# Audio blocks on one core: factor of LN1 spread by a transpose, residual added in PSUM, rounding by exponent bits

## The chip, the cores and the metric

The kernel runs on one core of one Trainium2 chip. The metric is the device time in microseconds (us) of one execution, from the first to the last instruction; lower is better. The core's engines each work through their own queue: TensorE (PE, with its weight loads as PEld), VectorE (DVE), ScalarE (ACT), GpSimd (POOL) and SyncE (SP, which issues the transfers).

## The reference

The input is 16 rows of 120,000 samples. Each row becomes 1,872 frames of 256 values, and each frame a vector of 256 features:

```
h = frames(x) * hanning @ W + b                      # tokeniser
n = layernorm(h)                                     # LN1
gate_x, gate_a = sigmoid(block_linear(n)), sigmoid(block_linear(n))
a = exp(-8 * gate_a * softplus(a_param))
normed = n * gate_x * sqrt(max(1 - a*a, 1e-7))
h = h + p * cumsum(normed / p),  p = shifted cumprod(a), held above 1e-7
y = layernorm(h)                                     # LN2
y_q = mxfp4_pseudo_quant(y, delta_act)               # blocks of 32 features
h = h + y_q @ weight_q.T + bias
```

The quantiser takes the largest magnitude of each block of 32, makes a power-of-two scale from its exponent, multiplies it by `2**d` with one `d` for the whole tensor, rounds the scaled values to the eight magnitudes of FP4 and scales back.

## The kernel before

A row of 1,872 frames is worked in four units of 468 frames, a unit in four tiles of 117 frames. Up to the recurrence the data lie with features on partitions (two halves of 128) and frames along the free dimension; from LN2 on a tile has 117 frames on partitions and 256 features along the free dimension. PE turns one layout into the other with transposes (`turn_h2`).

The program runs over steps. In a step, row r is in stage 1 (audio, projection, LN1), row r-1 in stage 2 (gates and the recurrence) and row r-2 in stage 3 (LN2, quantiser, feed-forward). The order of every queue is written out by hand: each engine's `body(step)` goes over `q` = 0 to 3 and does one unit of each stage in a fixed order, so an instruction that waits holds up all that is behind it on its engine. Semaphores carry the dependences. Units of stage 3 lag the audio by 8 (`TURN`), 9 (`ROUND`) and 10 (`FFN`) units.

These are the pieces that the change and the prediction's steps touch, in the order in which a stage 3 unit meets them:

- PE `turn_h2` (L385): 8 transposes per unit from `resid` into PSUM (`hbank`, two buffers). It waits until the unit before the last was stored away (`out_done`) and until POOL has added the recurrence's output to `resid` (`add_residual`, L896).
- DVE `stats2` and `stats2_joined` (L777, L785, L787): mean and variance of a tile. The start of L777 marks the start of a unit.
- POOL `rstd2_of` (L903 to L907): adds epsilon, takes the power -0.5, negates the mean, multiplies the two. Each of the four waits for the one before.
- ACT `normalise2` (L563): y2, the output of LN2.
- DVE `block_exponents` (L794 to L800): largest magnitude of each block and the exponent.
- POOL `scale_down` (L913 to L915): two small products that make `scale` and `inv_scale`, then y2 times `inv_scale`, 117x1024.
- DVE `round_fp4` (L809 to L816): five passes over 117x1024; they come at the head of the next `q`.
- POOL `scale_up` (L923), PE `turn_quant` (L396), ACT `copy_quant` (L571), PE `feed_forward` (L404, L407), which adds to the same `hbank`, and ACT `output` (L581).

DVE also runs four long pieces of the recurrence of row r-1 in each step: `gated` (L761) in units 1 and 2, `running_sum` (L756) at the end of unit 1 and in unit 2, and in unit 3 `recurrence` for both halves (L767, L771). POOL has `difference` (L890) in unit 2, twice, and `add_residual` four times a step: two of them between unit 3 and unit 0. In stage 1 POOL computes LN1's factor (`rstd1_of`, L876) and writes it as four diagonal matrices (`diag`, L878), which PE multiplies by ones to spread the factor over all partitions (`spread_rstd`, L467).

## Time and profile before

| what | value |
|---|---|
| median of 3 runs | 1639.91 us (1637.3 to 1642.46) |
| profiled execution, span | 1635.9 us |
| PE busy | 1320.5 us (81%), 6408 matmuls |
| DVE busy | 1188.6 us (73%), 1608 instructions |
| ACT busy | 850.2 us (52%), 1306 instructions |
| POOL busy | 1194.8 us (73%), 756 instructions |
| mean granted TensorE clock | 0.733 |

The span is the profiled execution's own time; the median of the runs lies 4.0 us above it. An instruction counts as busy from its start to its end, also while something blocks it, so the busy time of DVE and POOL is not the time that their arithmetic needs. The granted clock is 1.00 at 2.4 GHz and 0.50 at 1.2 GHz.

### The profile page before, as it was taken

The numbers are of one execution on the slowest core, as the hardware profiler recorded it, in microseconds if no ns is written. First come the engines' busy times: TensorE is split into PE (matmuls) and PEld (weight loads), VectorE is DVE, ScalarE is ACT, GpSimd is POOL, SyncE is SP. The second block draws the span as 40 slices with busy tenths as digits, with TensorE's granted clock in tenths as the row PEclk, the third lists the DMA queues.
The fourth block names the chain that finished last, engine by engine and source line by source line (L and its number), as shares of the span: only waits on it lengthen the run. The fifth ranks groups of instructions, "written<-read, shape, count | busy, mean of one in ns | idle before, by whom it ended". The sixth has DMA issues, their size and how long they took to land.

```text
span 1635.9 us, 19533 instructions
## 1 busy us (share of the span) xinstructions
PE 1320.5 (81%) x6408; PEld 987.7 (60%) x6408; DVE 1188.6 (73%) x1608; ACT 850.2 (52%) x1306; POOL 1194.8 (73%) x756
## 2 busy tenths in 40 slices
PE   2888888897989889897888979898888988785445
PEld 2766667575666656676665766666666665653333
DVE  4157778777788787768788776887777787777753
ACT  1265554655554556546555654655555555553422
POOL 0136879777887887778788777878777787977642
PEclk9888678596867769576777967677686767767555
DMA  1000010100000010000001000000100000000001
GB/s 46 18 8 19 13 42 24 35 31 27 28 26 29 24 42 24 31 24 25 29 24 42 24 30 24 29 29 21 42 24 31 24 24 24 13 24 24 24 24 35
DMA packets 49238, 44.13 MB, mean 27 GB/s; under 512 B 3459, under 2 KB 49158, under 8 KB 49158
## 3 DMA queue, kind: packets, MB, share of 16 engines
q1 hardware_dynamic: 49158, 42.95, 8.3%
q8 instruction: 64, 1.05, 0.3%
q14 instruction: 16, 0.13, 0.0%
HBM read 12.27 MB, written 30.67 MB: 26 GB/s over the span
## 4 chain that ended last, share of the span: by engine, by line
POOL 48%; issue 29%; PE 9%; DVE 7%; ACT 4%; DMA 1%; POOLq 1%; SPq 1%; ACTq 0%; DVEq 0%
POOL rstd L904 7%; POOL var_eps L903 7%; POOL ratio L890 6%; POOL resid L896 6%; POOL inv_scale L914 5%; POOL rstd L876 5%; POOL diag L878 4%; POOL scale L913 3%; PE hbank L407 2%; ACT y L563 2%; PE work L429 2%; POOL quant L923 2%; POOL scaled L915 1%; DVE rounded L814 1%; DVE amax L794 1%
## 5 line engine op out<-in xcount | busy, mean ns | idle before, releaser
L441 PE MATMUL work<-normed,gate_w 128*128 128x468 f32 x512 | 310.8, 747 | 34.8 <-DVE var L742 34.1
L563 ACT ACTIVATE y<-hbank,shift,rstd 117x256 f32<-117x256 f32 x256 | 123.6, 563 | 284.5 <-POOL shift L907 284.4
L581 ACT ACTIVATE out_sb<-hbank,mean_out 117x256 f32<-117x256 f32 x256 | 100.3, 474 | 262.6 <-PE hbank L407 262.6
L407 PE MATMUL hbank<-f_hi,quant_t 128*117 128x256 f32 x512 | 221.2, 439 | 0.0
L794 DVE TENSOR_REDUCE amax<-y 117x32 f32<-117x1024 f32 x64 | 78.1, 1220 | 167.8 <-ACT y L563 167.8
L441 PEld LDWEIGHTS work<-normed,gate_w 128*128 128x128 f32 x512 | 114.8, 247 | 139.1 <-issue 77.6
L876 POOL TENSOR_TENSOR rstd<-var,minus_half 117x4 f32<-117x4 f32 x64 | 118.0, 1843 | 104.9 <-DVE var L742 104.9
L407 PE MATMUL hbank<-f_lo,quant_t 128*117 128x256 f32 x512 | 186.9, 372 | 0.0
L913 POOL TENSOR_TENSOR scale<-pow,quarter_col 117x32 f32<-117x32 f32 x64 | 59.2, 926 | 172.5 <-DVE inv_pow L800 172.5
L923 POOL TENSOR_TENSOR quant<-rounded,scale 117x1024 bf16<-117x1024 bf16 x64 | 122.3, 1911 | 83.5 <-DVE rounded L816 83.5
L404 PE MATMUL hbank<-bias,ones_bf 3*117 3x256 bf16 x256 | 106.8, 417 | 83.3 <-ACT quant_t L571 83.3
L407 PEld LDWEIGHTS hbank<-f_hi,quant_t 128*117 128x117 f32 x512 | 131.7, 257 | 49.2 <-issue 39.6
L915 POOL TENSOR_TENSOR scaled<-y,inv_scale 117x1024 f32<-117x1024 f32 x64 | 155.1, 2424 | 5.0
L896 POOL TENSOR_TENSOR resid<-resid,cum 128x936 f32<-128x936 f32 x64 | 148.6, 2331 | 0.0
L903 POOL TENSOR_TENSOR var_eps<-mv,eps_col 117x4 f32<-117x4 f32 x64 | 119.4, 1866 | 37.2 <-DVE mv L787 37.2
L458 PE MATMUL work<-inv_d_col,squares 128*117 128x1 f32 x1024 | 142.2, 268 | 2.7 <-issue 2.7
L458 PEld LDWEIGHTS work<-inv_d_col,squares 128*117 128x117 f32 x1024 | 139.0, 222 | 2.7 <-issue 2.6
L771 DVE TENSOR_TENSOR_SCAN cum<-ratio,gx 128x1872 f32<-128x1872 f32 x32 | 139.4, 4356 | 1.1
L407 PEld LDWEIGHTS hbank<-f_lo,quant_t 128*117 128x117 f32 x512 | 139.8, 273 | 0.0
L528 ACT ACTIVATE resid<-work,tok_bc 128x468 f32<-128x468 f32 x128 | 83.0, 648 | 107.0 <-PE work L429 105.3
L756 DVE TENSOR_TENSOR_SCAN cum<-ga,cap 128x1872 f32<-128x1872 f32 x32 | 133.9, 4183 | 2.4 <-ACT ga L541 2.1
L385 PE MATMUL hbank<-ident,resid 128*117 128x128 f32 x512 | 87.4, 326 | 53.5 <-ACT out_sb L581 31.5
(133 smaller groups left out, 3270.1 us busy)
## 6 DMA issues: line engine op xcount, KB each, us to landing
out_dram<-out_sb SPq DMA_DIRECT2D x64, 468.0 KB
raw<-x_dram SPq DMA_DIRECT2D x16, 708.0 KB
gx<-L_tok_W_dram SPq DMA_DIRECT2D x1, 256.0 KB
gx<-L_ffn_weight_dram SPq DMA_DIRECT2D x1, 256.0 KB
gate_w<-L_attn_ig_w_dram SPq DMA_DIRECT2D x8, 4.0 KB, 1.6
gate_w<-L_attn_ag_w_dram SPq DMA_DIRECT2D x8, 4.0 KB, 1.6
ident<-ident_dram SPq DMA_DIRECT2D x1, 64.0 KB
tmp_small<-hann_dram SPq DMA_DIRECT2D x1, 1.0 KB
```

What stands on the lines that cost most here:

```text
L407: last = mm(o, quant_t[:, k, t, 0:TILE], w[:, k, :], start=False, stop=(k == 1 and w is f_lo), skip_group_check=True)
L441: mm(o[:, 0:UNIT], gate_w[:, g, k, :], normed[:, row.parity, k, u * UNIT:(u + 1) * UNIT], start=True, stop=True).then_inc(signal, 1)
L458: last = mm(o[0:TILE, t:t + 1], squares[:, k, t * TILE:(t + 1) * TILE], inv_d_col[:, :], start=(k == 0), stop=(k == 1))
L563: last = f(y2[:, t, :], hbank[0:TILE, 2 * (q % 2) + t // 2, (t % 2) * D:(t % 2 + 1) * D], ACT.Identity, bias=shift2[:, t:t + 1], scale=rst ...
L756: v.tensor_tensor_scan(cum[:, k, 2:], ga[:, k, :], cap[:, k:k + 1].broadcast_to([P, FRAMES]), 0.0, ALU.add, ALU.min).then_inc(cum_done, 1)
L771: v.tensor_tensor_scan(cum[:, k, 2:], ratio[:, k, :], gx[:, k, :], 0.0, ALU.mult, ALU.add).then_inc(rec_done, 1)
L876: g.tensor_tensor(rstd1[:, :], var1[:, :], minus_half[0:TILE, :], ALU.pow).then_inc(rstd1_done, 1)
L896: g.tensor_tensor(part, part, cum[:, :, 2 + u * UNIT:2 + (u + 1) * UNIT], ALU.add).then_inc(h2_done, 1)
L903: chain(g.tensor_tensor(var_eps[:, :], mv[:, :, 1], constant(eps_col, TILES), ALU.add), row, q, 1)
L904: chain(g.tensor_tensor(rstd2[:, :], var_eps[:, :], minus_half[0:TILE, :], ALU.pow), row, q, 2)
L915: g.tensor_tensor(scaled.rearrange("p t (b c) -> p (t b) c", c=BW), y2.rearrange("p t (b c) -> p (t b) c", c=BW), per_block(inv_scale[:, : ...
L923: g.tensor_tensor(quant.rearrange("p t (b c) -> p (t b) c", c=BW), rounded.rearrange("p t (b c) -> p (t b) c", c=BW), per_block(scale[:, : ...
```

## The change

There are four edits to the loop, and some constants of the setup follow them.

1. **LN1's factor.** `diag` and its multiplication by ones go. PE transposes the column of factors, read 128 times by a broadcast, against the identity: 4 transposes per unit in place of 4 fp32 matmuls.
2. **Residual.** The recurrence writes to a buffer of its own (`rec`), and `turn_h2` transposes both `resid` and `rec` into the same place of PSUM, the second on top of the first: 16 transposes per unit in place of 8. `add_residual` goes from POOL. The second scan of the recurrence (`recurrence`) now waits until all units of the row before have been turned, which the order of DVE's queue has already asked for.
3. **Small steps of LN2 and of the scales.** Epsilon and the sign of the mean move from POOL to two small DVE instructions. The factor `2**d` is folded into LN2's variance, so that `scale` and `inv_scale` are the bare powers of two that DVE makes; POOL's two products go.
4. **Rounding and feed-forward.** The rounding step's exponent is masked with one bit less, the upper clamp moves into the addition (a scalar_tensor_tensor instead of a tensor_tensor), `magic` becomes fp32, and the last clamp does one operation instead of two. The four bias matmuls of a unit now come ahead of the 16 others.

```diff
             def turn_h2(row, q):
-                wait(pe, h2_done, row.v * UNITS + q + 1)
+                wait(pe, rec_done, (row.v + 1) * HALVES)
 
                 wait(pe, out_done, row.v * UNITS + q - 1)
                 for t in range(TILES):
-                    for k in range(HALVES):
...
+                    at = q * UNIT + t * TILE
+                    for source in (resid[:, row.parity], rec):
+                        for k in range(HALVES):
...
             def feed_forward(row, u):
                 for t in range(TILES):
-                    o = hbank[0:TILE, 2 * (u % 2) + t // 2, (t % 2) * D:(t % 2 + 1) * D]
-                    mm(o, ones_bf[:, :], bias3[:, :], start=False, stop=False, skip_group_check=True)
+                    mm(tile(t), ones_bf[:, :], bias3[:, :], start=False, stop=False, skip_group_check=True)
+                for t in range(TILES):
                     for k in range(HALVES):
...
             def spread_rstd(row, u):
-                wait(pe, diag_done, row.v * UNITS + u + 1)
+                wait(pe, rstd1_done, row.v * UNITS + u + 1)
...
-                    last = mm(o[:, t * TILE:(t + 1) * TILE], ones[0:TILE, :], diag[:, t, :],
-                              start=True, stop=True)
+                    last = nc.tensor.transpose(o[:, t * TILE:(t + 1) * TILE],
+                                               rstd1[:, t:t + 1].broadcast_to([TILE, P]),
+                                               ident[0:TILE, 0:TILE])
...
-                last.then_inc(stats2_done, 1)
+                chain(last, row, q, 2)
+                v.tensor_scalar(neg_mean[:, :], mv[:, :, 0], -1.0, None, ALU.mult)
+                v.tensor_scalar(var_eps[:, :], mv[:, :, 1], EPS, var_scale[0:TILE, 0:1], ALU.add,
+                                ALU.mult).then_inc(stats2_done, 1)
...
+                chain(v.tensor_scalar(magic[:, :, :], shifted[:, :, :], 1.5, TWO_22, ALU.max, ALU.mult),
+                      row, q, 7)
+                chain(v.scalar_tensor_tensor(shifted[:, :, :], scaled[:, :, :], 6.0, magic[:, :, :], ALU.min,
+                                             ALU.add), row, q, 8)
                 wait(dve, quant_done, n)
...
-            def add_residual(row, u):
-                wait(pool, rec_done, row.v * HALVES + 2)
-                part = resid[:, row.parity, :, u * UNIT:(u + 1) * UNIT]
-                g.tensor_tensor(part, part, cum[:, :, 2 + u * UNIT:2 + (u + 1) * UNIT],
-                                ALU.add).then_inc(h2_done, 1)
...
             def rstd2_of(row, q):
-                chain(g.tensor_tensor(var_eps[:, :], mv[:, :, 1], constant(eps_col, TILES), ALU.add), row, q, 1)
-                chain(g.tensor_tensor(rstd2[:, :], var_eps[:, :], minus_half[0:TILE, :], ALU.pow),
-                      row, q, 2)
-                chain(g.tensor_tensor(neg_mean[:, :], mv[:, :, 0], constant(minus_col, TILES), ALU.mult), row, q, 3)
+                g.tensor_tensor(rstd2[:, :], var_eps[:, :], minus_half[0:TILE, :], ALU.pow).then_inc(rstd2_done, 1)
+                wait(pool, rstd2_done, n + 1)
                 g.tensor_tensor(shift2[:, :], neg_mean[:, :], rstd2[:, :], ALU.mult).then_inc(shift2_done, 1)
...
             def scale_down(row, q):
-                g.tensor_tensor(scale[:, :], pow2[:, :], constant(quarter_col, TILES * QB), ALU.mult)
-                chain(g.tensor_tensor(inv_scale[:, :], inv_pow2[:, :], constant(inv_2d4, TILES * QB), ALU.mult), row, q, 4)
```

On POOL, the rows from the last unit of one step to the first of the next (`quant` and `scaled` are the 117x1024 products, `rstd` is the power -0.5 of LN1 or LN2). Before:

```order
L915 TENSOR_TENSOR scaled<-y,inv_scale 117x1024 [waits pool_chain]
L876 TENSOR_TENSOR rstd<-var,minus_half 117x4 [waits bank0_taken]
L878 TENSOR_TENSOR diag<-ident,rstd 117x468 [waits rstd1_done]
L885 TENSOR_TENSOR mean_out<-mean_parts,mean_b 117x16
L896 TENSOR_TENSOR resid<-resid,cum 128x2x468 [waits rec_done] x2
L923 TENSOR_TENSOR quant<-rounded,scale 117x1024 [waits quant_turned,rounded_done]
L903 TENSOR_TENSOR var_eps<-mv,eps_col 117x4 [waits y2_done,stats2_done]
```

And of the change, at the same place:

```order
L893 TENSOR_TENSOR scaled<-y,inv_pow 117x1024 [waits rounded_done,pow2_done]
L867 TENSOR_TENSOR rstd<-var,minus_half 117x4 [waits bank2_filled,bank0_taken]
L872 TENSOR_TENSOR mean_out<-mean_parts,mean_b 117x16
L902 TENSOR_TENSOR quant<-rounded,pow 117x1024 [waits quant_turned,rounded_done]
L885 TENSOR_TENSOR rstd<-var_eps,minus_half 117x4 [waits y2_done,stats2_done]
```

Three large instructions have left the stretch between `scaled` and `quant`, and the one small one behind it.

On PE, the feed-forward and the turn of the next unit. Before:

```order
L404 MATMUL hbank<-bias,ones_bf 117x256 [waits quant_t_done]
L407 MATMUL hbank<-f_hi,quant_t 117x256
L407 MATMUL hbank<-f_lo,quant_t 117x256
L407 MATMUL hbank<-f_hi,quant_t 117x256
L407 MATMUL hbank<-f_lo,quant_t 117x256
L404 MATMUL hbank<-bias,ones_bf 117x256
...
L385 MATMUL hbank<-ident,resid 117x128 [waits out_done,h2_done]
L385 MATMUL hbank<-ident,resid 117x128 x7
```

And of the change:

```order
L404 MATMUL hbank<-bias,ones_bf 117x256 [waits quant_t_done]
L404 MATMUL hbank<-bias,ones_bf 117x256 x3
L408 MATMUL hbank<-f_hi,quant_t 117x256
L408 MATMUL hbank<-f_lo,quant_t 117x256
...
L382 MATMUL hbank<-ident,resid 117x128 [waits out_done,rec_done]
L382 MATMUL hbank<-ident,resid 117x128
L382 MATMUL hbank<-ident,rec 117x128 x2
L382 MATMUL hbank<-ident,resid 117x128 x2
```

The bias matmuls stand together, and the turn takes pairs from `resid` and `rec` by turns.

## Rows read from the trace of the kernel before

**Rows 1.** The page: busy us, share of the span, instructions, by engine.

```profile
PE 1320.5 (81%) x6408; PEld 987.7 (60%) x6408; DVE 1188.6 (73%) x1608; ACT 850.2 (52%) x1306; POOL 1194.8 (73%) x756
```

**Rows 2.** Timeline of DVE: start, us; the starts of LN2's statistics.

```profile
144.09 1.42 DVE L777 BATCH_NORM_STATS2 bn<-hbank 117x6 f32<-117x256 f32 x4 [3.57 <-PE hbank L385]
...
803.44 1.42 DVE L777 BATCH_NORM_STATS2 bn<-hbank 117x6 f32<-117x256 f32 x4 [1.01 <-PE hbank L385]
...
821.44 1.41 DVE L777 BATCH_NORM_STATS2 bn<-hbank 117x6 f32<-117x256 f32 x4
...
845.31 1.41 DVE L777 BATCH_NORM_STATS2 bn<-hbank 117x6 f32<-117x256 f32 x4
...
867.52 1.42 DVE L777 BATCH_NORM_STATS2 bn<-hbank 117x6 f32<-117x256 f32 x4 [1.35 <-PE hbank L385]
...
897.84 1.41 DVE L777 BATCH_NORM_STATS2 bn<-hbank 117x6 f32<-117x256 f32 x4
...
1555.29 1.42 DVE L777 BATCH_NORM_STATS2 bn<-hbank 117x6 f32<-117x256 f32 x4
```

**Rows 3.** Timeline after 867.52, by engine: DVE, POOL, ACT.

```profile
871.44 4.06 DVE L771 TENSOR_TENSOR_SCAN cum<-ratio,gx 128x1872 f32<-128x1872 f32 x1
...
871.54 4.75 POOL L904 TENSOR_TENSOR rstd<-var_eps,minus_half 117x4 f32<-117x4 f32 x1
...
876.89 1.93 ACT L563 ACTIVATE y<-hbank,shift,rstd 117x256 f32<-117x256 f32 x4 [4.68 <-POOL shift L907]
```

**Rows 4.** Timeline, the rounding before 897.84: DVE, then POOL.

```profile
889.35 0.68 DVE L809 TENSOR_SCALAR shifted<-scaled 117x1024 int32<-117x1024 int32 x1
...
892.69 3.07 DVE L814 TENSOR_TENSOR rounded<-shifted,magic 117x1024 bf16<-117x1024 f32 x1
...
892.69 4.94 POOL L896 TENSOR_TENSOR resid<-resid,cum 128x936 f32<-128x936 f32 x2
```

**Rows 5.** Timeline of DVE: first and last pass of the last unit's rounding.

```profile
1615.84 0.69 DVE L809 TENSOR_SCALAR shifted<-scaled 117x1024 int32<-117x1024 int32 x1 [2.54 <-POOL scaled L915]
...
1619.81 0.43 DVE L816 TENSOR_SCALAR rounded<-rounded 117x1024 bf16<-117x1024 bf16 x1
```

**Rows 6.** Groups by line: us in total, mean ns; POOL's and DVE's long operations.

```profile
L896 POOL TENSOR_TENSOR resid<-resid,cum 128x936 f32<-128x936 f32 x64 | 148.6, 2331 | 0.0
L890 POOL TENSOR_TENSOR ratio<-cum 128x1872 f32<-128x1872 f32 x32 | 119.4, 3732 | 4.0 <-DVE cum L756 4.0
L878 POOL TENSOR_TENSOR diag<-ident,rstd 117x468 f32<-117x468 f32 x64 | 112.4, 1756 | 5.0
L761 DVE TENSOR_TENSOR gx<-gx,normed 128x1872 f32<-128x1872 f32 x32 | 70.7, 2208 | 0.0
L767 DVE SCALAR_TENSOR_TENSOR gx<-ga,gx 128x1872 f32<-128x1872 f32 x32 | 67.4, 2107 | 3.3 <-ACT ga L555 3.3
```

**Rows 7.** Timeline between 845.31 and 867.52: ACT, then PE.

```profile
852.96 1.93 ACT L563 ACTIVATE y<-hbank,shift,rstd 117x256 f32<-117x256 f32 x4 [8.44 <-POOL shift L907]
...
857.53 0.46 PE L404 MATMUL hbank<-bias,ones_bf 3*117 3x256 bf16 x1 [2.04 <-ACT quant_t L571]
...
858.28 0.41 PE L407 MATMUL hbank<-f_lo,quant_t 128*117 128x256 f32 x1
858.50 0.41 PE L407 MATMUL hbank<-f_hi,quant_t 128*117 128x256 f32 x1
...
859.05 0.46 PE L404 MATMUL hbank<-bias,ones_bf 3*117 3x256 bf16 x1
...
865.45 2.03 PE L385 MATMUL hbank<-ident,resid 128*117 128x128 f32 x8 [1.75 <-ACT out_sb L581]
```

**Rows 8.** Busy time by stretch; the column behind POOL's is the granted clock.

```profile
865.00:869.00 4.00, 3.55 (x13) 3.34 (x14) 2.58 (x7) 3.45 (x3) 1.91 (x1) 0.50 0.40 120
```

**Rows 9.** Timeline between 803.44 and 821.44: DVE, then PE.

```profile
811.95 0.15 DVE L742 TENSOR_SCALAR var<-work 117x4 f32<-117x4 f32 x1
...
819.96 1.04 PE L385 MATMUL hbank<-ident,resid 128*117 128x128 f32 x8
```

110 lines of the change are left out of this document (43 added, 67 removed).

## The prediction

> **What bounds the kernel now.** I read the page first. No engine is full [rows 1]: PE is busy 81% of the span, POOL and DVE 73% each. So either a chain through several engines sets the pace, or engines hold each other up. The chain of work that ended last goes mostly over POOL, which makes POOL's small instructions the first suspects.
>
> Next I read the timeline of DVE alone, because one line, L777, starts each stage 3 unit. Call its start T. From the first T to the T of the last row's first unit lie 15 steps, (1555.29 - 144.09) / 15 = 94.1 us each [rows 2]. The step from 803.44 to 897.84 takes 94.4 us and is typical, so I work with it. Its four intervals are A = 18.0 (803.44 to 821.44), B = 23.9 (to 845.31), C = 22.2 (to 867.52) and D = 30.3 (to 897.84). What an edit is worth has to be asked of each interval, since each ends on another wait.
>
> Then I laid the timelines of DVE and POOL side by side. In D a scan of DVE runs from 871.44 for 4.06 us, and POOL's power of 117x4 numbers, started at 871.54, takes 4.75 us [rows 3]. It ends just after the scan. Later the residual additions on POOL take 4.94 us for two from 892.69, and the DVE pass that starts at the same time takes 3.07 us [rows 4]. So the two engines shut each other out, whole instructions at a time, when DVE reads two tensors or runs a fast pass in SBUF. That is why POOL's mean times are so large and why DVE's rounding takes 8.5 us in D (889.35 to 897.84) [rows 2, 4], but 4.4 us at the kernel's end, where POOL has nothing to do (1615.84 to 1619.81 + 0.43) [rows 5].
>
> **What the change does, interval by interval.** POOL loses `add_residual` (mean 2.3 us, 64 of them) and `diag` (1.8 us, 64 of them) [rows 6], besides four small ones. Those 261 us of busy time are no gain by themselves. They count where they stand in DVE's way.
>
> *D, the main term.* Both residual additions and `diag` stand between `scaled` and `quant`, so they fall into the rounding. Without them the rounding should run clean, since POOL is left with a 117x16 sum and waits for DVE: 8.5 to 4.4, a gain of 4.1. Its first half hardly moves. There the power waits for the scan whichever instruction stands ahead of it: the epsilon step that leaves POOL was waiting too. If the power gets its operands between the two DVE operations it can end with the scan, and not 0.8 later (871.54 + 4.75 = 876.29, the scan's end 875.50) [rows 3]. If not, D pays for two new DVE instructions of 0.15 each [rows 9]. Bounds -0.8 and +0.3; I take -0.2. In the second half `scaled` may now win against the next recurrence pass; what the pass then loses, `scaled` had lost before. D: -4.3. The cover this needs is PE's: the unit's turn must be ready. It has up to now waited for POOL's addition, and can now start when the recurrence ends, about 4 us sooner.
>
> *B.* One `ratio` (mean 3.7) [rows 6] stays inside the rounding, and has to, because `quant` stands behind it on POOL. The `gated` pass delays the power as it delayed the epsilon step. `scaled` no longer waits for the scan, but the scan now waits for `scaled`, and the rounding needs both. What goes is `diag`, of which a part lay beside DVE's own work. Bounds -1.8 and 0; I take -0.6.
>
> *C.* This interval ends on PE. y2 starts 7.65 after T (852.96 - 845.31) because of a scan; then come the copy, the feed-forward and the output, and the turn starts at 865.45, the next T following when it is through [rows 2, 7]. All of this runs at the lower clock of 1.2 GHz: 0.50 granted from 865 to 869 [rows 8]. A tile of the feed-forward takes 1.52 (857.53 to 859.05), while one matmul of it follows another in 0.22 (858.28 to 858.50) [rows 7]. Five times 0.22 is 1.10, so 0.42 goes on passing between the bias and the rest. With the four biases together that is paid once and not four times: -1.3. Against it stand 8 more transposes. The present 8 take 2.03 with their tail, so one costs 0.21 (the pace of the matmuls) to 0.25: +1.7 to +2.0. The two new DVE instructions (+0.3) and POOL's missing steps (about as much) cancel. C: +0.4 to +0.7, less what the power gains in front of y2; I take +0.3.
>
> *A.* Here PE ends the interval too, at the higher clock: the turn's 8 transposes take 1.04 and end at 821.00, just ahead of T = 821.44 [rows 2, 9]. 8 more cost about 1.0. The biases give back some 0.2 to 0.4 each three times over (up to 1.2), and four transposes in place of fp32 matmuls in the spreading some more, so PE's own work stays level. The gain is ahead of it: PE's audio stage waits for L742, 8.5 after T (811.95) [rows 2, 9], which stands behind y2 and so behind a residual addition and POOL's small steps. Bounds -1.8 and 0; I take -0.8.
>
> **The sum.** -0.8 - 0.6 + 0.3 - 4.3 = -5.4 per step, times 15 is -81. The three last units repeat C's path without the scan, so they stay; the first unit no longer waits for POOL's additions, and the last rounding chain is shorter by two small products: -3 together. The profiled execution took 1635.9, so 1635.9 - 84 = 1552. The median of the runs stood 4 above it: 1556.
>
> The addition in the rounding becomes a scalar_tensor_tensor on two fp32 tensors. In this kernel one of 1,872 elements takes 2107 ns against 2208 for a tensor_tensor [rows 6], so I cost it at nothing. The Trainium skill (Vector Engine (DVE) Microarchitecture Reference, section Points that are easy to get wrong) says that this shape halves its throughput with two SBUF sources that aren't bf16; by the rows of this case it is no slower than its sibling, which the page's sentence would have made twice as slow.
>
> **The rivals.**
> 1. *The blocking moves on.* POOL still has the power of LN1 and `ratio`, and without `diag` they come sooner, into other passes. Then D keeps 2 of its 4.3 and A nothing: -0.6 + 0.3 - 2.0 = -2.3, times 15 is -35: 1602. For it: a power that met a scan took 4.75. Against: powers block nothing for long, as they touch 4 elements. 17%.
> 2. *More is set free.* The power always ends with the scan (-0.6 more in D), A and B reach their lower bounds (-2.2), and PE stays at 2.4 GHz in some of C. A turn there takes 1.04 and not 2.03, so already a quarter of C's pieces at the higher clock give 0.5 or so more. -8.5 per step, 1509. Against: PE has to wait for `quant` ahead of C as before. 10%.
> 3. *Slower: PE's clock.* The change puts transposes where matmuls were (`spread_rstd`) and doubles those of the turn, ahead of and behind stages with tiny matmuls. PE ran a turn at 0.50 and was still there at 869 [rows 8]. If A falls to 1.2 GHz throughout, its turn takes 3.7 for 2.1, its feed-forward twice as long, and its five gate matmuls too: I put A at +6 and D, with less slack, at -2.3. 6 - 0.6 + 0.3 - 2.3 = +3.4, times 15 is +51: 1691. It decides from the point where A and D together lose 5.4. Against: matmuls of the projection and the gates stand between. The Trainium skill (TensorE: Matmul & The Clock Gate, section Part 4: PE-mode transpose) says that transposes don't count as activity that releases the clock; rows 8 agree as far as they go, a turn at half clock throughout. 7%.
> 4. *The scalar_tensor_tensor at half rate.* It would add 1.2 to the rounding in B and D, 2.4 per step: 1592. Rows 6 speak against it. 2%.
> 5. *No change.* D's rounding ends sooner, but PE isn't ready with the turn, since the 16 transposes, the gates and the feed-forward before it come in one row: D gains nothing (1556 + 15 x 4.3 = 1621), nor does A, which ends on PE too (+12 = 1633); without B's gain it is 1642. Against: that turn could start some 4 us sooner than it does. 4%.
>
> **How the numbers follow.** The forecast has 60%. Its own range, from the bounds of the terms (A, B 0 and -1.8, C 0 to +0.7, D -3.6 to -5.1), is 1525 to 1590. To leave out no more than 2 in 10 the range goes up to the first rival, 1604, and down to 1518. Within 0.3% (5 us, about what a measurement of this kernel can tell from no change) lies rival 5: 0.04. Slower is rival 3: 0.07. Faster: 0.89.
>
> **What would show it.** POOL's busy time falls from 1195 to under 850. The intervals between the starts of LN2's statistics read about 17, 23, 22.5 and 26; D's rounding takes under 5. The epsilon step's wait in front of a scan is now the power's. The feed-forward's four tiles take under 5 at the lower clock, the turn 3.5. I am wrong if A grows past 20 with a granted clock near 0.5, if D's rounding still takes 6 or more, or if D ends on a wait of DVE for PE's turn.

## The result and the profile after

The changed kernel took 1549.08 us (median of 4 runs, 1528.78 to 1554.87) against 1641.18 us for the kernel before in runs beside it (4 runs, 1637.3 to 1646.6). The ratio is 0.9408, 95% interval 0.9337 to 0.9480: 5.9% faster. The forecast was 1556. The profiled execution has a span of 1553.1 us; it is the slowest of the four and counts as slow (1.7% above the fastest, at a granted clock of 0.748 where the others have 0.742 to 0.753), so the ratio is that of the other three.

First the page of the changed kernel: busy us and share of the span by engine, and the engines' shares of the chain of work that ended last.

```profile
PE 1272.7 (82%) x6664; PEld 1013.2 (65%) x6664; DVE 1131.2 (73%) x1733; ACT 848.1 (55%) x1305; POOL 819.6 (53%) x372
...
PE 37%; DVE 22%; POOL 15%; ACT 12%; issue 11%; DMA 1%; SPq 1%; ACTq 0%; POOLq 0%; DVEq 0%
```

Beside [rows 1], POOL lost 375 us of busy time and PE 48, although PE has 256 instructions more. What POOL lost is four times what the kernel gained, so the busy time is no measure of the gain. Two rows on waits show what came in its place (us in total, times, longest).

```profile
DVE bn L776 <- PE hbank L382: 94.9, 39, 3.6
...
POOL quant L902 <- DVE rounded L820: 282.0, 64, 8.4
```

POOL now stands idle in front of `quant`; DVE waits for PE's turn (L382) in 39 of 64 units, where it waited in 31 before.

Now the timeline of DVE, with the starts T of LN2's statistics (L776). It answers to [rows 2]: four intervals of a typical step, and the first and the last T of the 15 steps.

```profile
150.40 0.76 DVE L776 BATCH_NORM_STATS2 bn<-hbank 117x6 f32<-117x256 f32 x2 [2.89 <-PE hbank L382]
...
857.48 1.42 DVE L776 BATCH_NORM_STATS2 bn<-hbank 117x6 f32<-117x256 f32 x4
877.17 1.43 DVE L776 BATCH_NORM_STATS2 bn<-hbank 117x6 f32<-117x256 f32 x4 [3.59 <-PE hbank L382]
899.92 1.42 DVE L776 BATCH_NORM_STATS2 bn<-hbank 117x6 f32<-117x256 f32 x4
922.10 1.43 DVE L776 BATCH_NORM_STATS2 bn<-hbank 117x6 f32<-117x256 f32 x4 [2.89 <-PE hbank L382]
948.08 1.43 DVE L776 BATCH_NORM_STATS2 bn<-hbank 117x6 f32<-117x256 f32 x4 [0.96 <-PE hbank L382]
...
1474.68 1.41 DVE L776 BATCH_NORM_STATS2 bn<-hbank 117x6 f32<-117x256 f32 x4
```

A single step can mislead, because A and D alternate between two lengths. So I took all 61 starts from the timeline and averaged each interval over the 15 steps. The same was done for every experiment. "Last three" is the mean of the intervals of the last row, which no other stage runs beside. The small letters name the experiments below. All of these are single profiled executions.

| kernel | A | B | C | D | step | last three |
|---|---|---|---|---|---|---|
| before | 18.4 | 23.8 | 22.2 | 29.7 | 94.1 | 16.8 |
| after | 18.2 | 22.7 | 22.1 | 25.3 | 88.3 | 16.8 |
| a: bias matmuls apart again | 18.0 | 22.8 | 23.6 | 27.2 | 91.6 | 18.2 |
| b: residual on POOL again | 19.1 | 22.7 | 20.4 | 28.4 | 90.7 | 14.7 |
| c: turn of `resid` only | 16.8 | 22.7 | 20.5 | 24.9 | 84.8 | 14.4 |
| d: `diag` back | 18.3 | 23.3 | 20.9 | 25.2 | 87.7 | 16.7 |
| e: small steps back | 16.9 | 23.2 | 21.5 | 26.7 | 88.3 | 16.6 |
| f: more POOL work in the rounding | 18.0 | 24.2 | 21.0 | 26.0 | 89.2 | 16.3 |
| g: more POOL work behind the shift | 18.0 | 22.7 | 22.0 | 25.2 | 87.9 | 16.8 |
| h: before + grouped bias matmuls | 18.5 | 23.8 | 20.8 | 30.1 | 93.2 | 15.5 |
| i: before + residual in PSUM | 18.7 | 23.7 | 23.9 | 28.5 | 94.7 | 18.3 |
| j: before + arithmetic of the rounding | 18.5 | 23.8 | 22.2 | 29.7 | 94.1 | 16.7 |
| k: after + early copy | 17.7 | 22.7 | 19.5 | 24.9 | 84.8 | 14.1 |
| l: k + late difference | 17.9 | 19.8 | 22.3 | 24.9 | 84.9 | 14.1 |

Between the two profiled executions the 15 steps lost 1411.2 - 1324.3 = 86.9 us (1555.29 - 144.09 against 1474.68 - 150.40), the end lost 2.2, and the head gained 6.3. Together that is 82.8, the difference of the spans. The 6.3 us of the head are no work of the change: the executions a to g, which run the changed kernel's head, have their first T between 142.2 and 145.9, while h and j, which run the old one, have it at 149.2 and 148.0.

The place of the main term is the end of D. This is the timeline of DVE, and then of POOL, in the interval from 922.10 to 948.08 (start, us). It answers to [rows 3, 4].

```profile
926.47 4.06 DVE L770 TENSOR_TENSOR_SCAN rec<-ratio,gx 128x1872 f32<-128x1872 f32 x1
...
942.73 0.68 DVE L811 TENSOR_SCALAR shifted<-scaled 117x1024 int32<-117x1024 int32 x1
943.45 0.69 DVE L813 TENSOR_SCALAR magic<-shifted 117x1024 f32<-117x1024 f32 x1
944.18 1.23 DVE L815 SCALAR_TENSOR_TENSOR shifted<-scaled,magic 117x1024 f32<-117x1024 f32 x1
945.44 1.22 DVE L818 TENSOR_TENSOR rounded<-shifted,magic 117x1024 bf16<-117x1024 f32 x1
946.70 0.43 DVE L820 TENSOR_SCALAR rounded<-rounded 117x1024 bf16<-117x1024 bf16 x1
```

```profile
924.41 2.79 POOL L885 TENSOR_TENSOR rstd<-var_eps,minus_half 117x4 f32<-117x4 f32 x1 [3.21 <-DVE var_eps L789]
927.28 3.24 POOL L887 TENSOR_TENSOR shift<-neg_mean,rstd 117x4 f32<-117x4 f32 x1
...
947.20 1.92 POOL L902 TENSOR_TENSOR quant<-rounded,pow 117x1024 bf16<-117x1024 bf16 x1 [4.92 <-DVE rounded L820]
```

The rounding runs clean, 4.40 us (942.73 to 947.13), and POOL is idle for 4.92 us until it ends. D can be taken apart here. The rounding begins 20.63 after T, where it began 21.83 after T before (889.35 - 867.52): -1.2. It is shorter by 8.49 - 4.40: -4.1. Then DVE waits 0.95 for PE's turn, which it didn't in that step before: +0.95. The sum is -4.34.

Over all 15 steps the parts look different. D came in two kinds before: in 8 steps the rounding took 6.9 and DVE then waited about 1.0 for PE (the row at 803.44 in [rows 2] is the end of one), in the others it took 8.6, or 7.8 in the last step, with no wait. In the mean the rounding begins 20.5 after T instead of 21.6 (-1.05) and takes 4.4 instead of 7.6 (-3.2), and the wait for PE is 0.4 instead of 0.5 (-0.15). It occurs in 6 of the 15 steps now.

The power no longer waits for the scan: it starts before it and takes 2.79. Now it is the shift, a product of 4 numbers per partition, that waits for the scan and ends with it (927.28 + 3.24 = 930.52; 926.47 + 4.06 = 930.53).

For C, the timelines of ACT and PE between 899.92 and 922.10, beside [rows 7]:

```profile
907.22 1.93 ACT L564 ACTIVATE y<-hbank,shift,rstd 117x256 f32<-117x256 f32 x4 [7.38 <-POOL shift L887]
909.02 1.87 ACT L548 ACTIVATE ga<-ga,neg16sp 128x1872 f32<-128x1872 f32 x1
910.77 0.96 ACT L572 ACTIVATE quant_t<-qbank 128x936 fp32r<-128x936 bf16 x1
```

```profile
911.78 1.10 PE L404 MATMUL hbank<-bias,ones_bf 3*117 3x256 bf16 x4 [1.68 <-ACT quant_t L572]
912.82 0.56 PE L408 MATMUL hbank<-f_hi,quant_t 128*117 128x256 f32 x1
...
918.32 0.75 PE L382 MATMUL hbank<-ident,resid 128*117 128x128 f32 x2 [1.75 <-ACT out_sb L582]
...
921.42 0.63 PE L382 MATMUL hbank<-ident,rec 128*117 128x128 f32 x2
```

The four bias matmuls take 1.10 together, and the feed-forward 911.78 to 916.58, 4.8. The turn takes 3.73 (918.32 to 922.05). Ahead of it all stands ACT's copy, `quant_t`: PE has waited for it since 910.1, and it stands behind y2 and one activation of 1,872 elements in ACT's queue.

For A, busy time by stretch in two neighbouring steps. The columns are the stretch, its length, the busy us of PE, PEld, DVE, ACT and POOL, the granted clock, the share of the transfers, and GB/s.

```profile
857.50:877.20 19.70, 19.00 (x102) 14.63 (x101) 9.99 (x26) 10.16 (x19) 7.92 (x6) 0.74 0.08 25
948.10:965.20 17.10, 17.10 (x108) 13.46 (x107) 10.06 (x25) 10.12 (x19) 6.50 (x6) 0.90 0.08 26
```

In both PE is busy nearly throughout, and DVE is half idle. The same work takes 19.7 us at a granted clock of 0.74 and 17.1 us at 0.90. The mean granted clock of A is 0.81 over the 15 steps, where it was 0.87 before. DVE waits for PE's turn at the end of A in 14 of 15 steps now, where it did in 4 before: in the other 11 DVE's own rounding, 6.7 us long with an addition on POOL beside it, ended A. That rounding takes 4.4 now.

### The profile page after: what moved, and what is told of

The parts are those of the page before. It is cut to its first block, busy times and chain, and to the rows that moved or that the text cites. A ratio compares the mean times of both kernels' runs of the same rounds, so it can differ in the third digit from the quotient of the medians.

```text
span 1553.1 us, 19644 instructions
## 1 busy us (share of the span) xinstructions
PE 1272.7 (82%) x6664; PEld 1013.2 (65%) x6664; DVE 1131.2 (73%) x1733; ACT 848.1 (55%) x1305; POOL 819.6 (53%) x372
## 4 chain that ended last, share of the span: by engine, by line
PE 37%; DVE 22%; POOL 15%; ACT 12%; issue 11%; DMA 1%; SPq 1%; ACTq 0%; POOLq 0%; DVEq 0%
POOL rstd L885 10%; PE hbank L408 9%; PE work L442 8%; PE hbank L382 7%; ACT y L564 4%; DVE bn L776 4%; DVE magic L813 4%; POOL shift L887 4%; PE work L430 3%; PE hbank L404 3%; PE work L459 3%; PE work L452 2%; DVE gx L765 2%; DVE shifted L815 2%; DVE rounded L818 2%
## 5 line engine op out<-in xcount | busy, mean ns | idle before, releaser
L902 POOL TENSOR_TENSOR quant<-rounded,pow 117x1024 bf16<-117x1024 bf16 x64 | 122.3, 1911 | 282.0 <-DVE rounded L820 282.0
L893 POOL TENSOR_TENSOR scaled<-y,inv_pow 117x1024 f32<-117x1024 f32 x64 | 154.3, 2410 | 193.6 <-DVE inv_pow L801 193.6
L885 POOL TENSOR_TENSOR rstd<-var_eps,minus_half 117x4 f32<-117x4 f32 x64 | 173.3, 2708 | 117.2 <-DVE var_eps L789 117.2
L867 POOL TENSOR_TENSOR rstd<-var,minus_half 117x4 f32<-117x4 f32 x64 | 161.2, 2518 | 119.2 <-DVE var L740 119.2
L408 PE MATMUL hbank<-f_hi,quant_t 128*117 128x256 f32 x512 | 186.9, 380 | 0.0
L776 DVE BATCH_NORM_STATS2 bn<-hbank 117x6 f32<-117x256 f32 x256 | 91.0, 418 | 94.9 <-PE hbank L382 94.9
L382 PE MATMUL hbank<-ident,resid 128*117 128x128 f32 x512 | 118.0, 318 | 34.3 <-ACT out_sb L582 31.5
L408 PEld LDWEIGHTS hbank<-f_hi,quant_t 128*117 128x117 f32 x512 | 132.7, 259 | 17.7 <-issue 17.7
L382 PEld LDWEIGHTS hbank<-ident,resid 128*117 128x117 f32 x512 | 93.9, 218 | 58.1 <-issue 54.9
L770 DVE TENSOR_TENSOR_SCAN rec<-ratio,gx 128x1872 f32<-128x1872 f32 x32 | 129.8, 4057 | 1.7
L452 PE MATMUL work<-wm_hl,audio_hi 128*117 128x2 f32 x512 | 123.3, 264 | 8.7 <-issue 5.2
```

The lines of the kernel that those rows point to most:

```text
L382: last = mm(hbank[0:TILE, 2 * (q % 2) + t // 2, (t % 2) * D + k * P:(t % 2) * D + (k + 1) * P], source[:, k, at:at + TILE], ident[:, :], i ...
L408: last = mm(tile(t), quant_t[:, k, t, 0:TILE], w[:, k, :], start=False, stop=(k == 1 and w is f_lo), skip_group_check=True)
L452: mm(o[0:TILE, P + 2 * t:P + 2 * t + 2], a[:, q % 2, t // 2, at:at + TILE], w[:, k, :], start=(k == 0 and n == 0), stop=(k == 1 and n == 1))
L770: v.tensor_tensor_scan(rec[:, k, :], ratio[:, k, :], gx[:, k, :], 0.0, ALU.mult, ALU.add).then_inc(rec_done, 1)
L776: last = v.bn_stats(bn6[:, t, :], hbank[0:TILE, 2 * (q % 2) + t // 2, (t % 2) * D:(t % 2 + 1) * D])
L867: g.tensor_tensor(rstd1[:, :], var1[:, :], minus_half[0:TILE, :], ALU.pow).then_inc(rstd1_done, 1)
```

## Experiments

There are three sets. Kernels a to e undo one part of the change, f and g give POOL work again, h to j make one part of the change alone in the kernel before. Kernels k and l follow what the others pointed to. Each was timed in 3 rounds beside the kernel before. Ratios are to the kernel before, with the 95% interval. A difference of 0.01 in the ratio is 16 us. The diffs are shortened: indices and arguments are left out, and `...` stands for whole pieces that are.

**a. Each bias matmul in front of its own tile again.**

```diff
 for t in range(TILES):
     mm(tile(t), ones_bf, bias3, ...)
-for t in range(TILES):
     for k in range(HALVES):
         for w in (f_hi, f_lo): ...
```

> The changed kernel with each tile's bias matmul in front of its own four matmuls again. My theory: three more passages between the bias and the rest in each unit, 0.37 each at the higher clock and 0.42 at the lower; A, C and D end on TensorE, so A +1.1, C +1.3, D +1.1, B 0: 3.5 per step, 1549 + 53 + 4 = 1606. Rival: TensorE isn't what ends A and D; then only C grows, 1549 + 23 = 1572.

Measured: 1603.04 us, ratio 0.9776 (0.9743 to 0.9809), 54 us above the changed kernel. That is close to the 1606 of the first theory. The table shows where: 1.5 in C, 1.9 in D, and 1.4 in each of the last three. The starts that end C and D in one step, from the timeline of DVE:

```profile
937.68 1.42 DVE L775 BATCH_NORM_STATS2 bn<-hbank 117x6 f32<-117x256 f32 x4 [4.28 <-PE hbank L382]
965.54 1.42 DVE L775 BATCH_NORM_STATS2 bn<-hbank 117x6 f32<-117x256 f32 x4 [2.83 <-PE hbank L382]
```

In D the rounding ends on time (4.4 us long), and then DVE waits 2.83 us for PE, where it waits 0.96 in the changed kernel. In the mean of the 15 steps the wait is 2.2 against 0.4. A is 18.0 in most steps of kernel a, at a granted clock of 0.91; the changed kernel takes 17.1 at 0.90. So at the same clock the grouping is worth 0.9 in A as well, and what hides it in the mean is the changed kernel's long A's of 19.7. The edit that the forecast booked in C protects D's gain as well.

**b. The residual on POOL again, 8 transposes per turn.** The four additions of `add_residual` stand again where they stood before.

```diff
-for source in (resid[:, row.parity], rec):
+for source in (resid[:, row.parity],):
...
+def add_residual(row, u):
+    g.tensor_tensor(part, part, rec[:, :, u * UNIT:(u + 1) * UNIT], ALU.add)
```

> The changed kernel with the residual addition back on GpSimd (8 transposes per unit, four additions of 128x936 per step at their former places); all else as changed. My theory: D gets its blocked rounding back (+3.5), A is about level (1.0 less for the turn, 0.8 more for a late quantised tile), C gains 1.7, B 0: +2 per step, 1549 + 30 = 1579. Rival, the residual edit is what carries nearly all of the gain: 1549 + 75 or more. Rival on the other side: the 16 transposes cost more than the additions did, and this kernel is faster than the changed one.

Measured: 1578.1 us, ratio 0.9659 (0.9613 to 0.9704), as expected (1579). DVE's first two passes of D's rounding, and POOL beside them:

```profile
861.99 2.34 DVE L812 TENSOR_SCALAR shifted<-scaled 117x1024 int32<-117x1024 int32 x1
864.36 2.55 DVE L814 TENSOR_SCALAR magic<-shifted 117x1024 f32<-117x1024 f32 x1
```

```profile
861.61 4.75 POOL L885 TENSOR_TENSOR resid<-resid,rec 128x936 f32<-128x936 f32 x2
```

Passes of 0.68 and 0.69 take 2.34 and 2.55 as soon as the additions lie beside them, and D's rounding takes 7.9 us. D is 3.1 longer. But C is 1.7 shorter, since PE's turn is half as long there. The edit trades one for the other: in a step it wins 3.1 + 0.9 and pays 1.7, and in the last three intervals it pays 2.1 each. A's 0.9 may be in part the clock's: the mean granted clock of A is 0.72 here and 0.81 in the changed kernel.

**c. The same turn of 8 transposes with no addition anywhere.**

```diff
-for source in (resid[:, row.parity], rec):
+for source in (resid[:, row.parity],):
```

> The changed kernel with the 8 transposes of the recurrence's output left out of each unit's turn (this leaves the recurrence's output out of the sum; the residual alone is turned). My theory: A and C end on TensorE, so A gets 1.0 us back, C 1.7, D up to 1.0 (what VectorE now waits for the turn): 3.6 per step, 1549 - 54 - 5 = 1490. Rival, TensorE's clock: the transposes also pull the clock down, then the long A's (near 19.7) fall by more than the 8 transposes' own time, A to 15.5 on average, and the mean granted clock rises clearly above 0.75: 1465.

This kernel leaves the recurrence's output out of the result. Measured: 1485.09 us, ratio 0.9073 (0.9031 to 0.9116), where 1490 was expected. It gives what 8 more transposes per unit cost: 1.4 us in A, none in B, 1.6 in C, 0.4 in D, 2.4 in each of the last three, 64 us in all. The rival that expected the clock to rise with fewer transposes fell: the mean granted clock is 0.734, against 0.748. Of the 1.4 us in A the turn itself accounts for 0.9 (1.04 instead of 1.91). The rest comes with the alternation, which is gone: A takes 17.1 to 17.5 in 12 of the 15 steps, at a granted clock of 0.80.

**d. The diagonal matrices of LN1's factor back**, on POOL, with the fp32 matmuls in `spread_rstd`.

```diff
-last = nc.tensor.transpose(o[...], rstd1[:, t:t + 1].broadcast_to([TILE, P]), ident[...])
+last = mm(o[...], ones[0:TILE, :], diag[:, t, :], start=True, stop=True)
...
+g.tensor_tensor(diag[:, :, :], ident[...], rstd1[...], ALU.mult).then_inc(diag_done, 1)
```

> The changed kernel with LN1's factor written as diagonal matrices on GpSimd and spread by fp32 matmuls with ones, as before. My theory: GpSimd's 0.8 us fall into the rounding in B (+0.8) and partly in D (+0.3), and 4 matmuls of two passes in place of 4 transposes take TensorE 0.4 more in A and D: 1.9 per step, 1549 + 28 = 1577. Rival, clock: matmuls in place of transposes hold the clock up and the long A's become short: 1535.

Measured: 1545.66 us, ratio 0.9433 (0.9408 to 0.9459). I had expected 1577. The change's first edit is worth nothing in the time here, though it takes over 100 us of busy time from POOL. B grows by 0.6, just what the forecast had put down to `diag`; C shrinks by 1.2. B's rounding takes 8.02 instead of 7.37. One pass in it is blocked by `ratio` in both kernels; with `diag` back a second one is, from the timeline of DVE, which takes 1.22 where nothing is in its way:

```profile
880.83 1.87 DVE L818 SCALAR_TENSOR_TENSOR shifted<-scaled,magic 117x1024 f32<-117x1024 f32 x1
```

C shrinks by the clock. The turn at its end begins 18.4 us after T in both kernels, but takes 3.7 in 14 of 15 steps of the changed kernel and 1.98 in 11 of 15 steps here. The first and the last row of such a turn, from the timeline of PE in the C from 887.32 to 907.75:

```profile
905.74 0.45 PE L385 MATMUL hbank<-ident,resid 128*117 128x128 f32 x2 [1.75 <-ACT out_sb L584]
...
907.33 0.38 PE L385 MATMUL hbank<-ident,rec 128*117 128x128 f32 x2
```

The granted clock is 1.00 from 905.70 to 907.80 here, and 0.50 over the turn of the changed kernel's C (918.30 to 922.10). So `diag` costs 0.6 in B, and a turn at the higher clock makes up for it; why that turn meets the higher clock here, no run shows. Kernel g, which has other work on POOL, keeps the changed kernel's 22.0 to 22.5 in C in 13 of 15 steps.

**e. LN2's epsilon, factor and sign back on POOL**, as three more small instructions and their waits.

```diff
-v.tensor_scalar(neg_mean[:, :], mv[:, :, 0], -1.0, None, ALU.mult)
-v.tensor_scalar(var_eps[:, :], mv[:, :, 1], EPS, var_scale[0:TILE, 0:1], ALU.add, ALU.mult)
+g.tensor_tensor(var_eps[:, :], mv[:, :, 1], eps_row[0:TILE, :], ALU.add)
+g.tensor_tensor(var_eps[:, :], var_eps[:, :], scale_row[0:TILE, :], ALU.mult)
...
+g.tensor_tensor(neg_mean[:, :], mv[:, :, 0], minus_row[0:TILE, :], ALU.mult)
```

> The changed kernel with epsilon, the factor of the variance and the sign of the mean on GpSimd again (three small instructions, each waited for, one more than before the change since the factor stands alone). My theory: 0.8 us on the way to y2 where nothing blocks (A and the last units), and the same behind a scan or pass in B, C and D, less the 0.3 of VectorE's two instructions: A +0.3 (its audio waits for the factor of LN1), B +0.5, C +0.5, D +0.5: 1.8 per step, 1549 + 27 + 2 = 1578. Rival, it is free since the power waits for VectorE anyway: 1549.

Measured: 1546.93 us, ratio 0.9437 (0.9412 to 0.9463). The rival had the time right, but not the reason: the small steps do cost something, as D grows by 1.5 and B by 0.5. A shrinks by 1.4 and C by 0.5, and there the granted clock is higher than in the changed kernel, 0.89 against 0.81 in the mean of A and 0.62 against 0.53 in C. The long A's of 19.7 don't occur. So again the clock covers the cost. The first line is the chain of waits of this kernel, as the page of the profile gives it, the second POOL's first small step in its timeline, in front of a scan:

```profile
issue 40%; POOL 36%; PE 10%; DVE 7%; ACT 4%; DMA 1%; POOLq 1%; SPq 1%; ACTq 0%; DVEq 0%
...
893.67 3.95 POOL L889 TENSOR_TENSOR var_eps<-mv,eps_row 117x4 f32<-117x4 f32 x1
```

The chain has turned from PE to POOL and "issue", much as in the kernel before (POOL 48%, issue 29%), and the time is the same. I take it that two paths are about equally long here, and that the chain names whichever was last by a hair. It was such a chain that made POOL's small instructions the first suspects.

**f and g. An addition of 128x936 on POOL in every unit**, with nobody waiting for its result: in f it stands behind `rstd1_of`, so that it runs into the rounding, in g behind the shift, where DVE does other work.

```diff
 # f
 if stage2(step) and q == 3:
     move_means(step.back(1))
+if turn:
+    extra()
```

```diff
 # g
 if turn:
     rstd2_of(*turn)
+    extra()
```

> The changed kernel with one more GpSimd instruction per stage 3 unit, a 128x936 fp32 sum into a spare tile (as large as one residual addition), behind LN1's factor and so in front of the product by the block scale; the output is unaffected. Theory of blocking: it shuts VectorE out of the rounding, so rounding grows by up to 2 us, but A and C have 3 us to spare because they end on TensorE. So B grows by about 2, D by about 1, A and C by 0: 3 us per step, 15 steps, about 1549 + 45 = 1594. Rival, length of GpSimd's queue: 2 us in each of 64 units wherever they stand, 1549 + 128 = 1677.

> The same extra sum, as often, but placed right behind the last small step of LN2 on GpSimd, where VectorE has no pass that needs the shared port and waits for ScalarE. Theory of blocking: A, B and D unchanged; C gets up to 1 us because a ratio pass and the scaling come behind it; 1549 to 1564. Rival, length of GpSimd's queue: 1677 as in the run before.

Measured: f 1557.36 us, ratio 0.9516 (0.9475 to 0.9556); g 1546.4 us, ratio 0.9471 (0.9425 to 0.9518). In g 110 us of busy time on POOL cost nothing that can be told, and the intervals are those of the changed kernel. In f they cost about 1 us per step, far less than expected. The pass in C's rounding that meets POOL's addition, and the addition:

```profile
922.85 2.65 DVE L816 SCALAR_TENSOR_TENSOR shifted<-scaled,magic 117x1024 f32<-117x1024 f32 x1
```

```profile
922.30 2.12 POOL L865 TENSOR_TENSOR spare<-gate_w 128x936 f32<-128x936 f32 x1
```

The blocking itself is as expected: a pass of 1.23 takes 2.65. But each addition blocks one pass for 1.1 to 1.4 us. In A and C, DVE would have waited for PE anyway. B grows by 1.4 and D by 0.8. C shrinks by 1.1, since its turn runs at the higher clock (1.98) in 12 of 15 steps, as in d. So what POOL's work costs depends on whether DVE is last in that interval, and the time of f is about 1 us per step better than the blocking alone would make it.

**h. The kernel before with grouped bias matmuls only.**

```diff
+for t in range(TILES):
+    mm(tile(t), ones_bf, bias3, ...)
 for t in range(TILES):
-    mm(o, ones_bf, bias3, ...)
     for k in range(HALVES): ...
```

> The kernel before with one part of the change alone: in each feed forward the four bias products come first and the sixteen large products behind them, as in the changed kernel. In the trace of before the third interval always ended on TensorE's turn, after 1.35 us of waiting, and the fourth in every second unit of four after 1.0; the first two did not wait for it. If the bound of an interval is what counts, grouping can win 1.35 and about 0.5 us in a step and some 4 us in the last row: 1638 - 15 x 1.9 - 4 = 1606 us. Rival: TensorE's time in the feed forward is worth the same anywhere, as much as the split cost in the changed kernel (1603 against 1549): 1584 us. Third: without the rest of the change it gives nothing, 1638 us.

Measured: 1619.75 us, ratio 0.9863 (0.9822 to 0.9903). I had expected 1606. It wins 1.4 in C and 1.3 in each of the last three, and nothing in D, which grows by 0.4. There 7 of the 15 steps end on the blocked rounding (8.6 us long in most), and the other 8 on PE, after waits of 0.9 to 1.9, since PE's turn for D doesn't come as much earlier as C's end does. That edit, worth 54 us in the changed kernel, is worth about 20 by itself.

**i. The kernel before with the residual in PSUM only.** `add_residual` goes, `rec` and the 16 transposes come.

```diff
-last = mm(hbank[...], resid[:, row.parity, k, ...], ident[:, :], is_transpose=True, ...)
+for source in (resid[:, row.parity], rec):
+    for k in range(HALVES):
+        last = mm(hbank[...], source[:, k, at:at + TILE], ident[:, :], is_transpose=True, ...)
...
-add_residual(step.back(2), 1)
```

> The kernel before with the residual added in PSUM alone (a buffer of its own for the recurrence, twice as many transposes in a turn, four additions fewer on GpSimd in a step), its rounding, its small steps and its order of bias products left. If what an edit is worth hangs on the others, TensorE's longer turn now stands uncovered where it already came last (about +1.7 us in the third interval), while the fourth loses the 2.5 to 4 us of its blocked rounding but stops at TensorE: -0.5 to -1 us in a step, so 1623 to 1632 us. Rival: the gain is GpSimd's and is the same as the undoing showed in the changed kernel (29 us): 1609 us. Third: the turns outweigh it, above 1638 us.

Measured: 1651.13 us, ratio 1.0082 (1.0060 to 1.0104). It is slower than before. Three of the four starts in a step now wait for PE, those that end C, D and A:

```profile
871.75 1.43 DVE L781 BATCH_NORM_STATS2 bn<-hbank 117x6 f32<-117x256 f32 x4 [3.05 <-PE hbank L388]
901.13 1.43 DVE L781 BATCH_NORM_STATS2 bn<-hbank 117x6 f32<-117x256 f32 x4 [2.51 <-PE hbank L388]
919.58 1.43 DVE L781 BATCH_NORM_STATS2 bn<-hbank 117x6 f32<-117x256 f32 x4 [1.97 <-PE hbank L388]
```

D's rounding has fallen from 6.9 or 8.6 to 5.0 or 5.1 us (4.4 in the last step), but D only by 1.2 in the mean, as DVE now waits for PE there (1.8 us in the mean, 0.5 before); C is 1.7 longer, and each of the last three 1.6. All three theories named a piece of it, and the one that had the turns outweigh the rest was right.

**j. The kernel before with the new arithmetic of the rounding only.** The exponent's mask stays the old one.

```diff
-chain(v.tensor_tensor(shifted, scaled, magic, ALU.add), row, q, 7)
+chain(v.scalar_tensor_tensor(shifted, scaled, 6.0, magic, ALU.min, ALU.add), row, q, 7)
+wait(dve, quant_done, n)
 chain(v.tensor_tensor(rounded, shifted, magic, ALU.subtract), row, q, 8)
-v.tensor_scalar(rounded, rounded, 6.0, -6.0, ALU.min, ALU.max)
+v.tensor_scalar(rounded, rounded, -6.0, None, ALU.max)
```

> The kernel before with the new arithmetic of the rounding alone: the power of two kept in 32 bits, the upper bound taken in the same instruction as the sum, the last instruction with one bound, and the wait for the quantised block moved behind them. Unblocked, the rounding took 5.05 us before and 4.41 after; so the intervals that end on it (first, second, half of the fourth) each lose 0.65 us at the most: 1.6 us in a step, 1638 - 24 = 1614 us. The long roundings of 6.9 and 8.6 in the fourth stay long, as GpSimd's additions lie in them. Rival: the fourth interval's 4.4 us came from this arithmetic, then it falls to 25.5 and the time to about 1575 us. Third: no change, 1638 us.

Measured: 1637.35 us (10 runs), ratio 0.9995 (0.9975 to 1.0015): no change, and no interval moves. The last three passes at the end of D:

```profile
895.46 1.87 DVE L810 SCALAR_TENSOR_TENSOR shifted<-scaled,magic 117x1024 f32<-117x1024 f32 x1
897.45 3.00 DVE L813 TENSOR_TENSOR rounded<-shifted,magic 117x1024 bf16<-117x1024 f32 x1
900.48 2.13 DVE L815 TENSOR_SCALAR rounded<-rounded 117x1024 bf16<-117x1024 bf16 x1
```

They take 7.0 us together where they take 2.9 unblocked, with the new arithmetic as with the old. I had expected 1.6 us per step from it, because the shortest rounding inside a step had fallen from 5.05 to 4.41. That was wrong: d has 5.05 with the new arithmetic, as soon as `diag` is back, and i has roundings of 4.39 with the old one. The 0.65 us were `diag`'s.

**k. ScalarE's copy of the turned block (L572) one unit earlier in its queue, ahead of y2.**

```diff
-if done:
-    copy_quant(*done)          # behind y2 and decay_squared, head of the next q
 ...
+if rounded:
+    copy_quant(*rounded)
 if turn:
     normalise2(*turn)
```

> The changed kernel with one move on ScalarE: the copy of the turned quantised tile stands ahead of y2 of the next unit, not behind it. My theory: in C the feed-forward waits 1.7 us for this copy, which waits behind y2 and a squared-decay pass; then C falls by 1.7, and the last units, which end on the same path, by 3 each: 1549 - 25 - 9 = 1515. Rival: ScalarE now waits for the turn and y2 comes later in A, D and B, which costs more than C gains: 1560.

Measured: 1488.33 us, ratio 0.9091 (0.9060 to 0.9123). I had expected 1515. It does all of the work and beats both kernels, the one before by 9% and the changed one by 4%. ACT's copy and PE's first bias matmuls in C (T is 863.35 and 882.56):

```profile
866.49 0.95 ACT L572 ACTIVATE quant_t<-qbank 128x936 fp32r<-128x936 bf16 x1 [3.21 <-PE qbank L393]
870.66 1.93 ACT L564 ACTIVATE y<-hbank,shift,rstd 117x256 f32<-117x256 f32 x4 [3.22 <-POOL shift L888]
```

```profile
873.47 1.10 PE L404 MATMUL hbank<-bias,ones_bf 3*117 3x256 bf16 x4
...
879.94 0.45 PE L382 MATMUL hbank<-ident,resid 128*117 128x128 f32 x2 [1.75 <-ACT out_sb L582]
```

The copy costs ACT nothing, since it waits for POOL's shift at that point anyway. It ends 4.1 after T instead of 11.8 (911.73 - 899.92), PE no longer waits for it, and in this step it reaches the turn at the higher clock, so that the turn takes 2.0 and not 3.7. C falls by 2.6 where I had 1.7, each of the last three by 2.7. A falls by 0.5 and D by 0.4, where I had nothing. The earlier copy and the higher clock of the turn are both in this, and no run takes them apart.

**l. k, with both differences of the running sum behind the shift on POOL.** The first one blocks a pass of B's rounding, and it was to leave it.

```diff
-if stage2(step) and q == 2:
-    difference(step.back(1), 0)
 if done:
     scale_up(*done)
 if turn:
     rstd2_of(*turn)
 if stage2(step) and q == 2:
+    difference(step.back(1), 0)
     difference(step.back(1), 1)
```

> The kernel with ScalarE's early copy (1488 us), and on GpSimd both differences of the running sum put between the shift and the product by the inverse block scale. In the trace of the early copy the first difference (3.5 us) ran beside the rounding of the second interval, whose second instruction took 3.68 us where it takes 0.69 elsewhere; that rounding took 7.37 us, the others 4.4. If the difference's place makes it, the rounding falls to 4.4 and the second interval from 22.7 to about 19.7 us; the second difference then ends about 1 us later and gives that back in the third: -2 us in a step, 1458 us. Rival: the product by the inverse scale, behind two differences, comes 3 us later and with it the rounding of the third interval: no gain, 1480 to 1500 us.

Measured: 1488.58 us, ratio 0.9093 (0.9072 to 0.9113), the same as k, as the rival had it. Every rounding now takes 4.4 us and B falls by 2.9, as meant. C grows by 2.8. From the timelines of DVE and POOL in C:

```profile
871.42 3.34 DVE L799 TENSOR_SCALAR amax_c<-amax,half_2d 117x32 f32<-117x32 f32 x1
```

```profile
868.16 6.57 POOL L879 TENSOR_TENSOR ratio<-cum 128x1872 f32<-128x1872 f32 x2
```

Now the second difference stands beside a DVE instruction of 0.24 us, which takes 3.34, and `scaled` waits for it. The blocked time has changed its place and hardly its size.

## Why the prediction was right, and where it wasn't

**Right: the mechanism of the main term.** The forecast put 4.3 of 5.4 us into D, through a rounding that no longer meets the residual additions and `diag`. The intervals measured -4.4 of -5.8, and the rounding fell to 4.4 as written. Kernel b shows that the additions did it (7.9 us with them), and kernel j that the arithmetic didn't. That the number fits so well is partly luck. I sized the term in a step whose rounding took 8.5, but over the 15 steps it took 7.6 in the mean, so that it gained 3.2 and not 4.1. The first half of D gained 1.05 where I had 0.2, and the two misses cancel. Why the first half gained more was not tested. One of my signs of being wrong did appear: D ends on a wait for PE's turn, 0.96 us at 948.08, in 6 of 15 steps. It did so in 8 of 15 before, which the step that I called typical doesn't show at its own end, and the mean wait hardly moved. So the cover that D needed was there, but only just.

**Right only with help: "that turn could start some 4 us sooner than it does".** This was my reason against rival 5, the one in which PE isn't ready. Kernel i is that rival, and worse: with the residual edit alone D gains 1.2 of 4.3, and the kernel gets 0.8% slower. Kernel a shows what kept rival 5 away, the bias matmuls in one row. The forecast gave them -1.3 in C and some back in A. Measured by kernel a they are worth 1.5 in C, nothing in the mean of A, 1.9 in D and 1.4 in each of the last three. D's part is the term that I didn't have.

**Wrong in size: A.** I forecast -0.8 and it was -0.2. A first step that failed is a reading, "Here PE ends the interval too". The row at 821.44 shows no wait for PE [rows 2], and only 4 of the 15 A's before show one; the others ended on DVE's blocked rounding. What was missing is a term for the clock. Leave out the first and the last step: at a granted clock of 0.90 and more A went from 17.9 to 17.1, which is the forecast's -0.8, and at 0.75 and less from 20.2 to 19.8. But 7 of these 13 steps are of the long kind now, and 4 were before. "So PE's own work stays level" holds at one and the same clock: the 8 transposes cost 0.9 (1.04 to 1.91), and the grouped biases give 0.9 (kernel a). The two kinds of A aren't new, A went from 16.9 to 21.2 before and goes from 15.4 to 20.2 now. Why more of them are long, no run shows.

**B and C.** B gained 1.1 where I had 0.6, inside my bounds; `diag` is 0.6 of it (kernel d). The rounding there went from 8.03 to 7.37, with one `ratio` still in it, as foreseen. C was to lose 0.3 and gained 0.1. Its terms hold: -1.3 for the biases (1.5 by kernel a), +1.7 to 2.0 for the transposes (1.6 by kernel c).

**The ends.** I gave -3, and the end measured -2.2. The last three intervals stayed at 16.8, since the same two terms cancel there. The head's +6.3 is no part of the change, as said above.

**The rivals.** Rival 3 (A at the lower clock throughout, 1691) didn't come, but a part of it did: A's mean granted clock fell from 0.87 to 0.81, and a long A shows 0.74. The Trainium skill (TensorE: Matmul & The Clock Gate, section Part 4: PE-mode transpose) says of transposes that the clock isn't released by them. In this kernel turns of 16 run at both levels: one takes 1.9 us at the end of A (875.22 to 877.13), behind gate matmuls, and one 3.7 at the end of C, behind a pause. That same turn, behind the same pause, takes 1.98 in most steps of kernel d. The mean granted clock went from 0.733 to 0.748 with 512 transposes more in the turns. No run here tells a turn's own share in that, since matmuls stand ahead of each. Rival 4 (the scalar_tensor_tensor at half rate, 1592) is settled: it takes 1225 ns, and the tensor_tensor of the same size also 1225. By the rule of the Trainium skill that I weighed (Vector Engine (DVE) Microarchitecture Reference, section Points that are easy to get wrong) it would have taken twice as long; for two fp32 tensors of 117x1024 the measurement decides against it. The groups by line of the changed kernel (us in total, mean ns):

```profile
L815 DVE SCALAR_TENSOR_TENSOR shifted<-scaled,magic 117x1024 f32<-117x1024 f32 x64 | 78.4, 1225 | 2.2
...
L818 DVE TENSOR_TENSOR rounded<-shifted,magic 117x1024 bf16<-117x1024 f32 x64 | 78.4, 1225 | 2.7
```

**The range.** My own range of 1525 to 1590 is narrower than the bounds that I gave for it: all taken at their ends they give 1506 to 1593. In D I had also widened them, since 4.1 with +0.3 and -0.8 is -3.8 to -4.9 and not -3.6 to -5.1. The result lies inside either.

**What each part is worth.** Alone in the kernel before: grouping -1.4%, residual +0.8%, arithmetic of the rounding 0.0%. That adds up to about -0.6%; together with `diag` and the small steps the measured change is -5.9%. Undone in the changed kernel: grouping costs 3.7%, the residual 2.5%, `diag` and the small steps nothing that the time shows, since PE's granted clock was higher in C (kernel d) or in A and C (kernel e). The parts are not additive, because an interval ends on the later of two: DVE, which the additions held up, and PE, which the turns made longer. Removing one limit uncovers the other. The pair of grouping and residual without the rest was not run, so that it makes up the whole gain is inferred from d, e and j, not shown, and since the clock has a share in d and e, it is a weak inference.

## What to carry to other kernels

Ask of each interval which two paths arrive last, and by how much the second is behind the first. An edit that shortens the first is worth only that distance, and one that looks idle by itself (20 us here) is worth its full size (54 us) once another edit has used the distance up. So test a part of a change both ways, alone and left out.

Busy time taken from an engine is not a gain, and busy time given to one is not a loss: some 110 us on POOL cost nothing at one place and about 10 at another. But before an edit is called free, put the granted clock of each interval beside its length. In kernels d, e and f the intervals that an edit lengthened were made up for, in whole or in part, by others in which PE ran at a higher clock, and the total alone doesn't show that. In the same way take the mean over all steps beside the typical one: D had two kinds of step, and the one that I read had the longer rounding. And look at what stands ahead of a late engine's first instruction: moving one copy of 0.95 us up in ACT's queue was worth 61 us, more than any part of the change.
